# Four transposes of a group placed one by one between the group's sampling matmuls

### What is the reference?

```python
def block(x):
    x = x + deform_conv(layernorm_over_channels(x))
    t = tokens(x)                                  # (4, 1024, 128)
    t = t + experts(layernorm(t))
    return image(t)

def deform_conv(x):
    off = conv3x3(x, w_off, b_off)                 # 9 taps, (dy, dx) of each pixel
    py, px = pixel row + ky + off_y, pixel column + kx + off_x
    sampled = bilinear_gather(x, py, px)           # (B, C, 9, H, W)
    out = einsum('bckhw,ock->bohw', sampled, w_conv)
    return relu(batchnorm(out))

def experts(x):                                    # x (4, 1024, 128)
    w = softmax(mean(x, 0) @ Wr + br)
    h = relu(bn(x @ W1[e])); h = relu(bn(h @ W2[e])); y = h @ Wo[e] + bo
    return sum over e of w[e] * y
```

### What does the change do?

The transposes and the sampling matmuls are now issued through functions for one instruction each, and their waits stand in functions of their own. In a group the order becomes: the waits of the transposes, transpose 0, the waits of the sampling, sampling matmul 0, transpose 1, matmul 1, transpose 2, matmul 2, transpose 3, matmuls 3, 4 and 5. `t_done` is still given by the last transpose and `s_done` and `s_part` by the same matmuls as before. In unit 0, which has no sampling, the four transposes stay together. No instruction is added or removed.

```diff
@@ -532,8 +532,7 @@
                 split_matmul(bank[y_bank(m)][:, 0:3 * P], (xh[:, rows, :], xl[:, rows, :]),
                              (wch[:, cols], wcl[:, cols])).then_inc(y_done, 1)
 
-            def turn(u, g):
-
+            def turn_wait(u, g):
                 n = 4 * u + g
                 if g == 0:
                     pe.wait_ge(sp_dve, u + 1)
@@ -542,13 +541,17 @@
                     pe.wait_ge(sq_lo, n - 2)
                 else:
                     pe.wait_ge(y_lo, n + 1)
-                for t in range(4):
-                    i, hf = divmod((4 * g + t - 1) % (2 * BANDS), 2)
-                    last = nc.tensor.transpose(bank[n % 3][:, t * P:(t + 1) * P],
-                                               s_p[:, u % 2, i, hf * BR:(hf + 1) * BR, :], ident[:, :])
-                last.then_inc(t_done, 1)
-
-            def sample(u, g):
+
+            def turn(u, g, t):
+
+                n = 4 * u + g
+                i, hf = divmod((4 * g + t - 1) % (2 * BANDS), 2)
+                last = nc.tensor.transpose(bank[n % 3][:, t * P:(t + 1) * P],
+                                           s_p[:, u % 2, i, hf * BR:(hf + 1) * BR, :], ident[:, :])
+                if t == 3:
+                    last.then_inc(t_done, 1)
+
+            def sample_wait(u, g):
                 b, k = divmod(u, TAPS)
                 pe.wait_ge(sq_lo, 4 * u + g + 1)
                 if k % 3 == 0:
@@ -563,18 +566,23 @@
                     pe.wait_ge(off_read, B)
                 if g == 2 and k == 0 and b >= 1:
                     pe.wait_ge(conv_read, GPI * b)
-                for j in (2 * g, 2 * g + 1):
-                    nb, band = SUMS[j]
-                    first = k == 0 and j == [n for n, _ in SUMS].index(nb)
-                    for q, (y, s_q) in enumerate(((yh, s_qh), (yh, s_ql), (yl, s_qh))):
-                        last = nc.tensor.matmul(bank[nb][:, band * P:(band + 2) * P],
-                                                y[:, u // 3 % 2, j, (k % 3) * P:(k % 3 + 1) * P],
-                                                s_q[:, u % 2, 2 * j * P:(2 * j + 2) * P],
-                                                start=(first and q == 0), stop=(k == TAPS - 1 and q == 2),
-                                                skip_group_check=True)
-                    if j == BANDS // 2 and k == TAPS - 1:
-                        last.then_inc(s_part, 1)
-                if g == 3:
+
+            def sample(u, g, part):
+
+                k = u % TAPS
+                half, q = divmod(part, 3)
+                j = 2 * g + half
+                nb, band = SUMS[j]
+                first = k == 0 and j == [n for n, _ in SUMS].index(nb)
+                y, s_q = ((yh, s_qh), (yh, s_ql), (yl, s_qh))[q]
+                last = nc.tensor.matmul(bank[nb][:, band * P:(band + 2) * P],
+                                        y[:, u // 3 % 2, j, (k % 3) * P:(k % 3 + 1) * P],
+                                        s_q[:, u % 2, 2 * j * P:(2 * j + 2) * P],
+                                        start=(first and q == 0), stop=(k == TAPS - 1 and q == 2),
+                                        skip_group_check=True)
+                if j == BANDS // 2 and k == TAPS - 1 and q == 2:
+                    last.then_inc(s_part, 1)
+                if g == 3 and part == 5:
                     last.then_inc(s_done, 1)
 
             pe.wait_ge(wc_split, 1)
@@ -591,9 +599,15 @@
                     if u < UNITS:
                         if u == 0 and g == 3:
                             offset_conv(2, range(TAPS))
-                        turn(u, g)
+                        turn_wait(u, g)
+                        for t in range(1 if u else 4):
+                            turn(u, g, t)
                     if u:
-                        sample(u - 1, g)
+                        sample_wait(u - 1, g)
+                        for part in range(6):
+                            sample(u - 1, g, part)
+                            if part < 3 and u < UNITS:
+                                turn(u, g, part + 1)
                     if u == 1 and g == 1:
                         offset_turn(2)
                     for m in y_blocks(u, g):
```

### Where does the old version spend its time?

The page is one execution under the profiler, slowest core; times in us unless marked ns, Lnnn a source line. Parts: engine busy times, 40 slices in busy tenths (PEclk is TensorE's granted clock), DMA queues, the critical chain, the costliest instruction groups (busy, mean ns, idle before and its releaser), DMA issues.

```text
span 459.0 us, 7889 instructions
## 1 busy us (share of the span) xinstructions
PE 425.1 (93%) x2802; PEld 358.2 (78%) x2802; DVE 408.5 (89%) x734; ACT 276.6 (60%) x475; POOL 268.9 (59%) x167
## 2 busy tenths in 40 slices
PE   5999899899999999999999868899999989999895
PEld 5775899899998999999999766456667666666673
DVE  4797898999789999999998678689999999999996
ACT  2374576576666767667675368765566556556650
POOL 2462568777588866875755057434655665555661
PEclk9999999999999999999999979999999999999999
DMA  7700000000000000000000310000000000000001
GB/s 244 203 1 1 1 1 2 1 0 2 1 2 0 1 3 1 0 1 1 1 2 1 117 67 3 0 0 1 23 2 23 0 23 23 0 23 0 23 0 47
DMA packets 8230, 9.74 MB, mean 21 GB/s; under 512 B 1517, under 2 KB 5613, under 8 KB 8197
## 3 DMA queue, kind: packets, MB, share of 16 engines
q1 hardware_dynamic: 8196, 9.29, 6.3%
HBM read 7.19 MB, written 2.10 MB: 20 GB/s over the span
## 4 chain that ended last, share of the span: by engine, by line
PE 58%; DVE 25%; issue 12%; ACT 2%; DMA 1%; SPq 1%; POOL 1%; DVEq 0%
PE bank L570 18%; PE bank L547 12%; PE bank L421 8%; DVE h2f L1080 7%; PE bank L423 6%; PE bank L422 6%; DVE h2l L1064 5%; DVE s_p L290 3%; PE bank L465 3%; DVE s_ql L940 2%; PE bank L438 2%; PE bank L695 1%; DMA xs<-in_x 1%; DVE xs L1070 1%; DVE xh L794 1%
## 5 line engine op out<-in xcount | busy, mean ns | idle before, releaser
L290 POOL TENSOR_TENSOR s_p<-hat 128x1792 f32<-128x1792 f32 x36 | 116.0, 3223 | 75.9 <-PE bank L547 68.6
L413 POOL TENSOR_TENSOR h1l<-h1f,h1h 128x512 fp32r<-128x512 f32 x64 | 91.3, 1427 | 72.0 <-ACT h1h L1258 71.9
L940 DVE TENSOR_TENSOR s_ql<-bank,s_qh 128x512 fp32r<-128x512 f32 x144 | 96.6, 680 | 7.1 <-ACT s_qh L1211 6.8
L570 PE MATMUL bank<-s_qh,yh 128*128 128x256 f32 x288 | 92.7, 322 | 1.6 <-DVE offs L807 1.6
L1211 ACT CAST s_qh<-bank 128x512 fp32r<-128x512 f32 x144 | 84.5, 587 | 15.8 <-PE bank L547 15.6
L547 PE MATMUL bank<-ident,s_p 128*128 128x128 f32 x576 | 86.2, 273 | 1.1 <-DVE s_ql L940 1.0
L1258 ACT ACTIVATE h1f<-bank,nrm 128x512 f32<-128x512 f32 x64 | 49.8, 779 | 56.7 <-PE bank L423 56.7
L1159 ACT CAST yh<-bank 128x384 fp32r<-128x384 f32 x96 | 45.9, 480 | 60.5 <-PE bank L423 60.2
L570 PE MATMUL bank<-s_ql,yh 128*128 128x256 f32 x288 | 80.7, 280 | 0.0
L570 PE MATMUL bank<-s_qh,yl 128*128 128x256 f32 x288 | 80.6, 280 | 0.0
L547 PEld LDWEIGHTS bank<-ident,s_p 128*128 128x128 f32 x576 | 69.6, 141 | 5.9 <-DVE s_ql L940 1.9
(11 more groups left out here) (143 smaller groups left out, 756.2 us busy)
## 6 DMA issues: line engine op xcount, KB each, us to landing
xs<-in_x SPq DMA_DIRECT2D x8, 256.0 KB, 5.1
xs<-in_x SPq DMA_DIRECT2D x4, 512.0 KB, 4.2
out<-xs SPq DMA_DIRECT2D x7, 256.0 KB, 2.0
wconv_s<-in_w_conv SPq DMA_DIRECT2D x1, 576.0 KB, 5.9
conv<-in_w2t SPq DMA_DIRECT2D x1, 512.0 KB, 6.8
conv<-in_wo SPq DMA_DIRECT2D x1, 512.0 KB, 8.0
conv<-in_w SPq DMA_DIRECT2D x1, 512.0 KB, 8.8
out<-xs SPq DMA_DIRECT2D x2, 128.0 KB, 2.0
```

What stands on the lines that cost most here:

```text
L290: return eng.tensor_tensor(s_p[:, u % 2, bands, :, :], h[:, :, 0:WIN].unsqueeze(3).to_broadcast([P, n, WIN, W]), h[:, :, WIN:HAT].unsqueez ...
L413: nc.gpsimd.tensor_tensor(h1l[:, e % 4, :], h1f[:, e % 4, :], f32(h1h[:, e % 4, :]), ALU.subtract).then_inc(h1_split, 1)
L570: last = nc.tensor.matmul(bank[nb][:, band * P:(band + 2) * P], y[:, u // 3 % 2, j, (k % 3) * P:(k % 3 + 1) * P], s_q[:, u % 2, 2 * j * P: ...
L940: nc.vector.tensor_tensor(s_ql[:, u % 2, part], bank[n % 3][:, :], f32(s_qh[:, u % 2, part]), ALU.subtract).then_inc(sq_lo, 1)
```

### How long did it take before?

| quantity | before |
|---|---|
| median of three runs | 464.13 us (463.86 to 464.19) |
| profiled execution, own time | 460.83 us |
| its span | 459.0 us |
| granted TensorE clock, mean | 0.992 |
| TensorE matmuls busy, whole span | 425.1 us (93%), 2802 matmuls |
| VectorE / ScalarE / GpSimd busy, whole span | 408.5 / 276.6 / 268.9 us |
| 70 to 280 us: TensorE / VectorE / ScalarE / GpSimd busy, of 210 us | 199.44 / 187.74 / 136.65 / 140.27 us |
| L547, the transposes of `s_p` | 576 (144 groups of four) |
| L570, the sampling matmuls | 3 forms, 288 each |

### What happened to the run time?

Run time went up by 1.3%.

The kernel with the change takes 469.86 us (median of four executions, 467.70 to 471.96) against 464.0 us: a ratio of 1.0128 with an interval of 1.0069 to 1.0186, slower by 1.3% or 5.9 us. The forecast was 465.3 us with a range up to 469.0.

A forecast was written before the change was run, and what follows sets the result against it. TensorE was taken to bound the sampling stage, busy 199.4 of 210 us. Mixing changes 144 groups by 0; the later release at image changes adds 1.0 to 1.4 us: 464.13 + 1.2 = 465.3 us, range 462.8 to 469.0.

The forecast's parts named there:

- the slot of a transpose with a sampling matmul behind it: Sampling stage, TensorE: this slot costs 0.11 us as well, so mixing changes 144 groups by 0.
- the whole 1.2 us of the forecast: Change of an image: the 0.35 us later release, paid at three or four places, makes 1.0 to 1.4 us.
- the 4 us that it named for the slower side: Sampling groups: a switch of type costing 0.01 us would add 432 x 0.01 = 4 us; slower had chance 0.47.
- the load of the next weights: TensorE in a sampling group: most likely the reason for the 0.11 us slot, whoever needs the weights.
- the way to the other side: 144 sampling groups: 0.08 us saved at three more pairs each, 35 us, for 430 us; faster had chance 0.17.
- strongest rival: First sampling matmul of a group: its 0.08 us come from the wait, not the load; saves 35 us; faster 0.17.
- three or four places at the change of an image: Sampling stage: VectorE has no slack there, so each place pays the 0.35 us later release, 1.0 to 1.4 us.
- The chain that the forecast put at the change of an image: Transposes through s_qh, s_ql and a 3.20 us s_p product on VectorE to TensorE's next matmul; pays 0.35 us.
- in an ordinary unit VectorE has that much slack: Sampling units without a change of image: VectorE absorbs the 0.35 us later end of the fourth transpose.

### Why was the prediction wrong?

A group is four transposes and six sampling matmuls, a unit is four groups, and the convolution has 36 units.

**The main cause.** The change makes the kernel 1.3% slower (ratio 1.0128, 1.0069 to 1.0186) because the last transpose of a group is done about 0.35 us later, and others wait for it: ScalarE's copy of the turned group, the low part that VectorE forms from it, and GpSimd's product for the next sampling matrix, which VectorE's own product and cast wait out. Without a fall of the clock the 36 units take 5.1 us more (230.04 against 224.93 us), and at most 1.7 us of it are slots of TensorE. The release is shown by taking it back in the places that matter: with the transposes kept together in the first three units, in the units without a projection and in the last group ahead of each, and one by one in the other 77 groups, the 36 units are 1.3 us longer than before instead of 5.1 us, and the ratio is 1.0018 (0.9983 to 1.0053). The same kernel also takes back the wait for the offsets in unit 1, which is 0.3 us of that.

**Nearly right: mixing alone costs almost nothing.** The forecast put the slot of a transpose with a sampling matmul behind it at 0.11 us, as for one with a transpose behind it, from a single such pair in a group. The trace after has four such pairs in a group, 0.23 us each with the matmul's 0.12. Three more switches cost 0.012 us in a group; the forecast had 0. Over the 140 groups that are mixed that is 1.7 us, more than the whole 1.2 us of the forecast, and within the 4 us that it named for the slower side.

The forecast named the load of the next weights as the likely cause of the slot. In the traces before and after every matmul has a load of its own, 2802 for 2802. What a load costs by itself shows in the kernel before at the 16 matmuls of a single column that `prepare` issues (L509), and beside them at eight small transposes with less to load (L737; start us, us, engine, line, op, names, shapes):

```profile
119.45 1.87 PEld L509 LDWEIGHTS bank<-nrm,conv 128*128 128x128 f32 x16
119.57 1.84 PE L509 MATMUL bank<-nrm,conv 128*128 128x1 f32 x16
...
289.51 0.57 PEld L737 LDWEIGHTS bank<-ident,lgt 16*128 16x128 f32 x8
289.52 0.66 PE L737 MATMUL bank<-ident,lgt 16*128 16x16 f32 x8 [0.91 <-DVE lgt L1035]
```

A load of the first kind is recorded 0.19 us long and one of the second 0.14 us, so the first start (1.87 - 0.19) / 15 = 0.112 us apart and the second (0.57 - 0.14) / 7 = 0.06 us. A slot with 128x128 weights to load is thus 0.11 us long even where a matmul has one column to do, and transposes and sampling matmuls both have such weights (L547 and L570, loads of 128x128). That the load alone sets a transpose's slot is not shown: eight transposes with weights of only 128x24 (L749, from 293.90 us) are 0.11 us apart as well, (1.05 - 0.27) / 7.

**Right: the way to the other side did not open.** The forecast's strongest rival was that the 0.08 us by which the first sampling matmul of a group is recorded too long came from its wait, so that 35 us could be saved. In the trace after every sampling matmul behind a transpose is recorded 0.36 or 0.37 us long in place of 0.28, with and without a wait ahead of it, and no slot became shorter.

**Wrong: how many places pay the later release.** The forecast had 0.35 us in three or four places at the change of an image, 1.2 us in all. The size of one was right (0.31 to 0.33 us), the count was not: seven groups pay it, 2.3 us, an eighth is 0.33 us longer by the wait for the offsets, and smaller waits of 0.04 to 0.10 us, 1.3 us in all, stand in and behind each unit without a projection. Nor was the path the one named. The chain that the forecast put at the change of an image stands two to three units ahead of it, where the next image is cast. There the stretch from ScalarE's copy over VectorE's product of 3.20 us to TensorE's next matmul took 5.27 us after and 5.63 us before, as that product, which waits GpSimd out and takes 0.41 us where it begins ahead of GpSimd's work, took in the later release. The loss stood ahead of it, in VectorE's cast of the next image: TensorE's wait behind the cast grew from 0.32 to 0.64 us.

**Wrong: "in an ordinary unit VectorE has that much slack".** The step looked at the path from the transposes over ScalarE to VectorE and left out GpSimd, which the same transposes release. Before, GpSimd's product of 3.2 us ran from 207.94 to 211.15 us and VectorE's product, begun at 210.11, ended 0.29 us after it. With GpSimd's product started later against it, VectorE's lasts 1.67 us instead of 1.33 us, and the image's cast 1.94 us instead of 1.60 us. In the kernel with those 77 groups alone one by one, the transposes that release these GpSimd products stand together again, and both are back at 1.33 and 1.60 us. In the kernel before 29 of VectorE's 36 products begin beside a GpSimd product, in the kernel after 31, and each of them ends 0.27 to 0.29 us after it, wherever that falls. What holds VectorE up until then is not shown.

**Missed: transposes that filled a wait.** In unit 1 the four transposes of a group used to run ahead of a sampling matmul that waits for the offsets; now three stand behind it, and the wait grew from 1.61 to 1.91 us, a third of a microsecond in every trace of the change. In one of its two traces TensorE then worked on for about 3.4 us at a granted clock of 0.50, which costs 1.6 us; by their mean clock of 0.987 to 0.989 it was four of eight executions. In none of the twelve executions with only unit 1 put back in the old order did the mean clock fall under 0.991, and that kernel is slower by 0.8% (ratio 1.0079, 1.0053 to 1.0104). These twelve ran on another chip, and the change itself was not run beside them: that the wait lets the clock fall is likely and not shown.

**The sum.** 5.1 us in every execution and 1.6 us in half of them make 5.9 us, the measured difference of the medians (469.86 - 464.0). The first two traces also differ by 4.5 us in the expert stage, and nothing ties that to the change: the unchanged kernel's own stage took 126.9 us in one trace and 129.7 us in another, and a kernel in which three of the four transposes stood as a block three matmuls later took 126.9 us there too. Why the clock falls in one execution and not in the next stays open, as does where each of the waits of 0.04 to 0.10 us comes from; they were not taken apart one by one.

### What carries over to other kernels?

Before work is moved within the order of one engine, list every engine that its last instruction releases, not only those on the path in view: here the forgotten one, GpSimd, was idle 41% of the time, and yet its start decided how long VectorE was held up. Independent work ahead of a wait fills it for nothing; putting it behind the instruction that waits turns it into time, here 0.30 us (a wait of 1.91 us in place of 1.61). If two orders are equal in slots, take the one that releases earlier, and mix only in the groups whose release nobody is waiting for.

### What did the runs show of the hardware?

- VectorE's product of 128x256 lasts 0.41 us where it begins ahead of GpSimd's work (192.58 us of the kernel before, GpSimd's begins at 192.74) and up to 3.29 us where it begins beside GpSimd's product of 3.21 us (second trace of before); beside such a product it ends 0.27 to 0.29 us after GpSimd's, in every trace. A cast of 128x1024 beside it ends 0.55 us after it (190.90 + 1.60 against 188.73 + 3.22 us in the kernel before).
- After an idle time of 1.9 us of TensorE the granted clock fell to 0.50 in one of the two traces of the change and came back about 3.4 us later; at 0.50 the matmuls of 384 columns start 0.32 us apart, at 1.00 0.17 to 0.18 us. By the mean clock it was four of its eight executions, and all five of the kernel with three transposes as a block behind the waiting matmul. After 1.6 us, on another chip, it was none of twelve.
- A further switch from an fp32 transpose to an fp32r matmul and back costs 0.003 to 0.004 us (0.003 us a group for one more, 0.012 us for three more).
- 16 matmuls of one column, each with 128x128 weights of its own, start 0.112 us apart (L509 of the kernel before); eight transposes of 16x16 with 16x128 weights 0.06 us (L737).
- A loop with VectorE and GpSimd side by side ran at two lengths for the same code, 19.54 to 19.62 us and 20.46 to 20.54 us for a tile, and changed between them within one execution (the kernel before, second trace: three tiles of 20.47 to 20.51 us, then three of 19.55 or 19.56 us).
